# Both token tiles convolved in blocks of 256 columns, with D times x added by diagonal products, in a fused two-layer network

**Profile.** One profiled execution on the slowest core, in us unless ns is written; L12 is line 12 of the kernel. 1 busy time (PEld: TensorE's weight loads), 2 busy tenths in 40 slices (PEclk: granted clock), 3 DMA queues, 4 the chain that ended last, 5 costly groups with the idle time before them and its releaser, 6 DMA issues.

```text
span 259.1 us, 6144 instructions; the slowest of 8 cores (254.9 to 259.1 us)
## 1 busy us (share of the span) xinstructions
PE 230.7 (89%) x2315; PEld 182.6 (70%) x2315; DVE 178.4 (69%) x504; ACT 100.5 (39%) x235; POOL 69.1 (27%) x116
## 2 busy tenths in 40 slices
PE   6599797789986869799999998989899889999994
PEld 2387585689855557577879664567777479999993
DVE  1488867535579967413687677796978448997786
ACT  2445533233037657388322265554343122222220
POOL 1438963740047000002020333374531000000000
PEclk9869979999999979799999999999999999999999
DMA  6699900000000009100000002766775002870000
GB/s 155 164 292 275 311 21 4 1 0 3 0 0 3 2 29 325 40 4 3 0 3 1 0 4 59 252 242 196 271 270 186 0 0 67 278 266 4 4 0 20
DMA packets 6877, 24.31 MB, mean 94 GB/s; under 512 B 1344, under 2 KB 1600, under 8 KB 6336
## 3 DMA queue, kind: packets, MB, share of 16 engines
q1 hardware_dynamic: 6560, 22.43, 27.2%
q10 hardware_dynamic: 288, 1.49, 2.1%
HBM read 23.70 MB, written 0.13 MB: 92 GB/s over the span
## 4 chain that ended last, share of the span: by engine, by line
PE 72%; DVE 11%; issue 5%; POOL 5%; ACT 4%; DMA 2%; POOLq 0%; ACTq 0%; DVEq 0%
PE psum L809 67%; DVE area L1577 4%; PE psum L828 2%; DMA X<-in_x_dram 2%; DVE area L1737 1%; PE psum L950 1%; DVE H L1869 1%; ACT area L726 1%; POOL area L1960 1%; POOL area L2054 1%; POOL small_work L1906 1%; POOL area L1965 1%; PE psum L1064 1%; DVE area L1432 1%; DVE area L1561 1%
## 5 line engine op out<-in xcount | busy, mean ns | idle before, releaser
L809 PE MATMUL psum<-area 128*64 128x65 f32 (+7 forms) x1248 | 94.7, 265 | 6.5 <-ACT area L588 2.3
L809 PEld LDWEIGHTS psum<-area 128*64 128x64 f32 (+5 forms) x1248 | 78.3, 140 | 21.2 <-issue 5.8
L1906 POOL TENSOR_TENSOR small_work<-small_work,pw 128x1 f32<-128x1 f32 (+1 forms) x16 | 9.2, 577 | 91.5 <-DVE small_work L1352 85.7
L809 PE MATMUL psum<-identb 128*128 128x512 bf16 x69 | 20.8, 424 | 3.8 <-POOL identb L2123 2.0
L1577 DVE TENSOR_REDUCE area<-psum 128x2 f32<-128x512 f32 x32 | 19.9, 675 | 3.6 <-PE psum L809 3.5
L785 ACT ACTIVATE area<-psum 128x128 f32<-128x128 f32 x34 | 9.4, 278 | 33.4 <-PE psum L809 32.3
L636 ACT ACTIVATE area<-psum 128x512 f32<-128x512 f32 x32 | 17.5, 599 | 8.3 <-PE psum L809 8.3
L1869 DVE SCALAR_TENSOR_TENSOR H<-psum,area,H 128x256 f32<-128x256 f32 x32 | 15.5, 484 | 1.2
L809 PE MATMUL psum<-AT,w_mamba 128*128 128x128 f32 x128 | 15.6, 278 | 0.7 <-ACT AT L499 0.7
L1737 DVE TENSOR_REDUCE area<-psum 128x2 f32<-128x512 f32 x24 | 15.0, 681 | 1.7 <-PE psum L809 1.7
L726 ACT ACTIVATE area<-psum 128x512 f32<-128x512 f32 x24 | 12.6, 598 | 9.1 <-PE psum L809 9.1
(11 more groups left out here) (283 smaller groups left out, 376.3 us busy)
## 6 DMA issues: line engine op xcount, KB each, us to landing
area<-in_experts_dram SPq DMA_DIRECT2D x31, 384.0 KB, 4.6
w_mamba<-in_mamba_dram SPq DMA_DIRECT2D x1, 2816.0 KB, 14.9
w_mamba<-in_mom_dram SPq DMA_DIRECT2D x1, 2440.0 KB, 12.4
w_fexp<-in_fexp_dram SPq DMA_DIRECT2D x1, 2056.0 KB, 22.6
w_w_in<-in_w_in_dram ACTq DMA_DIRECT2D x1, 1288.0 KB, 9.0
w_w_in<-in_experts_dram SPq DMA_DIRECT2D x3, 384.0 KB, 4.6
w_ctx<-in_ctx_dram SPq DMA_DIRECT2D x1, 512.0 KB, 5.1
w_rot<-in_rot_dram SPq DMA_DIRECT2D x1, 512.0 KB, 15.8
```

The source lines that it names most:

```text
L809: return nc.tensor.matmul(out, lhsT, rhs, start=first, stop=last)
L1906: nc.gpsimd.tensor_tensor(out, base, pw[:, 0:out.shape[-1]], ALU.pow).then_inc(*K.step("pool", name))
```

**Starting point.**

| what | value |
| --- | --- |
| device time, median of 3 runs | 261.2 us |
| device time of the profiled execution | 260.85 us |
| its span on the slowest core (core 3) | 259.1 us |
| spans of the eight cores | 254.9 to 259.1 us |
| TensorE (PE) busy | 230.7 us, 89% |
| VectorE (DVE) busy | 178.4 us, 69% |
| ScalarE (ACT) busy | 100.5 us, 39% |
| GpSimd (POOL) busy | 69.1 us, 27% |
| chain that ended last, by engine | PE 72%, DVE 11%, issue 5%, POOL 5%, ACT 4%, DMA 2% |
| granted TensorE clock, 11 to 16 us and 16 to 20 us | 0.52 and 0.74 of full |
| granted TensorE clock, 20 to 28 us | 1.00 of full |

**Computes.**

```python
h = rmsnorm(hidden_states, norm1_w)
zxbcdt = h @ in_proj_w
z = zxbcdt[..., :D_INNER]                      # 512 channels
xBC = zxbcdt[..., D_INNER:D_INNER + CONV_DIM]  # 768 channels
dt = jax.nn.softplus(zxbcdt[..., -NHEADS:] + dt_bias)
xBC = jax.nn.silu(dw_causal_conv(xBC, conv_w, conv_b))   # 4 taps
...
y = ssd(xs, dt, A, Bm, Cm)                     # chunks of 128 tokens
y = y + D_param[None, None, :, None] * xs
y = rmsnorm(y * jax.nn.silu(z), mixer_norm_w)
h1 = res + y @ out_proj_w
h2 = rmsnorm(h1, norm2_w)
mlp = jax.nn.silu(h2 @ gate_w) * (h2 @ up_w) @ down_w
```

**Change tried.**

- The projection of x, B, C is made for both tiles at once, 256 columns to a matmul, in place of 128 (tile 0) and 131 (tile 1, with three columns computed again for the taps). z is made likewise, in two banks of two channel blocks.
- The taps, the SiLU and the z gate go over both tiles at once, on ScalarE (in the same form, not shown) and on VectorE. They leave the two tile streams and become `conv`, the head of the fourth stream.
- GpSimd makes four diagonal matrices of D, and TensorE adds D times x into the bank of `y` by four products for each tile. The four VectorE instructions for each tile that did it go, and the gate product reads the bank directly.
- The sums of squares go to a PSUM bank of their own, halfway through the output projection, and their mean is taken without waiting for the whole projection.
- The digits of `WEAVE` are new.

```diff
 WEAVE = dict(
-    tensor=("111221100101110110230220020210122011101000013002113230000000000000300000110100101100111000000111"
-            "10011010000000111100000011001011111011011111101111111101111001010101000011111101111000011111"),
-    vector=("231111100001101111220000010111210000111000001100132130000000000000000000011111111111111110111100"
-            "010100101001011111011011"),
-    scalar=("101111102120101110200002210110201101030031233000003011100100000010000001000000111111110111111111"
-            "0011010010011111110000110111"),
-    pool=("2222233331322220111000010101001101"))
+    tensor=("302313323311111100002222211001021211100000130021231300000000301000000001100000110011110100000001"
+            "0011101001100011010000011001011111011011111101111111101111001010110000011111101111000011111"),
+    vector=("333333330131211001021201111020001110000011001321300000000000000000001011111111111111110111000101"
+            "00110000111111010111"),
+    scalar=("333233302331131110022210111200110000321330000310011010000000010000100000011011111101111111110011"
+            "010100011111011000011111"),
+    pool=("2222323133322212110000010011001101"))
 
...
+        b.DD = view(1, 6144, [P, KI, P])
...
-        STREAM = ("mamba_conv", "mamba_ssd", "mamba_out", "rot_in", "rot_turn", "rot_max", "rot_heads", "rot_out",
+        STREAM = ("mamba_ssd", "mamba_out", "rot_in", "rot_turn", "rot_max", "rot_heads", "rot_out",
                   "low_rank", "mom_in")
...
-            streams = [parts(0, *STREAM), parts(1, *STREAM), parts(None, "context"), parts(None, "weights", "feature_map")]
+            streams = [parts(0, *STREAM), parts(1, *STREAM), parts(None, "context"), parts(None, "conv", "weights", "feature_map")]
...
@@ -849,22 +850,24 @@
                     last = times_rows(ps[:, i * MH:(i + 1) * MH], b.AT[:, :, own_of(i)], w_in[:, :, DI + NCH * P:])
                 last.then_inc(*K.step("tensor", "dt"))
 
-            def mamba_conv(i):
+            def conv():
+
+                def channels(ps, c, at):
+                    for k in range(KD):
+                        last = mm(ps[:, (c % 2) * T:(c % 2 + 1) * T], w_in[:, k, at + c * P:at + (c + 1) * P],
+                                  b.AT[:, k, :], k == 0, k == KD - 1)
+                    return last
 
                 for j in (2, 0, 1):
                     yield
-                    ps = take(("xbc", j, i), CONV_BANKS)
-                    for c in (2 * j, 2 * j + 1):
-                        for k in range(KD):
-                            last = mm(ps[:, (c % 2) * T:][:, 0:P + reach(i)], w_in[:, k, DI + c * P:DI + (c + 1) * P],
-                                      b.AT[:, k, i * P - reach(i):(i + 1) * P], k == 0, k == KD - 1)
-                    last.then_inc(*K.step("tensor", ("xbc", j, i)))
-                yield
-                ps = take(("z", i), EARLY_BANKS)
-                for c in range(KI):
-                    for k in range(KD):
-                        last = mm(ps[:, own_of(c)], w_in[:, k, own_of(c)], b.AT[:, k, own_of(i)], k == 0, k == KD - 1)
-                last.then_inc(*K.step("tensor", ("z", i)))
+                    ps = take(("xbc", j), CONV_BANKS)
+                    channels(ps, 2 * j, DI)
+                    channels(ps, 2 * j + 1, DI).then_inc(*K.step("tensor", ("xbc", j)))
+                for j in range(KI // 2):
+                    yield
+                    ps = take(("z", j), EARLY_BANKS)
+                    channels(ps, 2 * j, 0)
+                    channels(ps, 2 * j + 1, 0).then_inc(*K.step("tensor", ("z", j)))
 
             def mamba_ssd(i):
 
@@ -886,26 +889,30 @@
 
                 ps = take(("cb", i), EARLY_BANKS)
                 stay_warm(ps, "cb", i)
+                pe.wait_ge(*K.ready("vector", ("silu", KI // 2)))
                 for n, s in enumerate((i, 0)[:i + 1]):
-                    pe.wait_ge(*K.ready("vector", ("silu", KI, s)))
                     last = mm(ps[:, own_of(n)], b.XBC[:, KI, own_of(s)], b.XBC[:, KI + 1, own_of(i)])
                 last.then_inc(*K.step("tensor", ("cb", i)))
                 yield
-                pe.wait_ge(*K.ready("vector", ("silu", 0, i)))
                 ps = take(("xsT", i), EARLY_BANKS)
                 for c in range(KI):
+                    pe.wait_ge(*K.ready("vector", ("silu", c // 2)))
                     last = nc.tensor.transpose(ps[:, own_of(c)], b.XBC[:, c, own_of(i)], ident[:, :])
                 last.then_inc(*K.step("tensor", ("xsT", i)))
                 yield
 
+                pe.wait_ge(*K.ready("pool", "diagonals"))
+                ps = take(("y", i), EARLY_BANKS)
+                for c in range(KI):
+                    mm(ps[:, own_of(c)], b.DD[:, c, :], b.XBC[:, c, own_of(i)], c == 0, False)
+                yield
                 pe.wait_ge(*K.ready("vector", ("x_dt", 0)))
                 pe.wait_ge(*K.ready("vector", ("M", i)))
-                ps = take(("y", i), EARLY_BANKS)
                 for h in range(MH):
                     for n, (m, e) in enumerate(decays(i)):
                         s = 0 if m == "x" else i
                         last = mm(ps[MP * (h % 2):MP * (h % 2) + MP, own_of(h // 2)], b.XDT[:, s, h * MP:(h + 1) * MP],
-                                  e[:, h, :], n == 0, n == i)
+                                  e[:, h, :], False, h >= MH - 2 and n == i)
                 last.then_inc(*K.step("tensor", ("y", i)))
 
             def mamba_out(i):
@@ -913,13 +920,19 @@
                 pe.wait_ge(*K.ready("vector", ("gated", i)))
                 pe.wait_ge(*K.ready("pool", "mo_scaled"))
                 ps = take(("mo", i))
-                for k in range(KI):
-                    last = mm(ps[:, 0:D], b.YT[:, k, own_of(i)], w_mo[:, k, :], k == 0, k == KI - 1)
-
+                squares = take(("ss", i))
+
+                def projected(n):
+                    for k in range(n, n + KI // 2):
+                        last = mm(ps[:, 0:D], b.YT[:, k, own_of(i)], w_mo[:, k, :], k == 0, k == KI - 1)
+                    return last
+
+                projected(0)
                 pe.wait_ge(*K.ready("scalar", ("y_square", i)))
                 for k in range(KI):
-                    last = mm(ps[:, D:D + 1], b.SQ[:, k, own_of(i)], ones[:, 0:1], k == 0, k == KI - 1)
-                last.then_inc(*K.step("tensor", ("mo", i)))
+                    last = mm(squares[:, 0:1], b.SQ[:, k, own_of(i)], ones[:, 0:1], k == 0, k == KI - 1)
+                last.then_inc(*K.step("tensor", ("ss", i)))
+                projected(KI // 2).then_inc(*K.step("tensor", ("mo", i)))
                 yield
                 turn_rows(("h2T", i), b.H[:, i, :], K.ready("vector", ("h2", i)))
                 for j in range(KG // 2):
...
@@ -1411,45 +1424,46 @@
                 nc.vector.tensor_tensor(b.dA, b.dt, aneg.unsqueeze(1).broadcast_to([P, NT, MH]), ALU.mult).then_inc(
                     *K.step("vector", "dA"))
 
-            def taps(j, i):
-
-                ps = K.bank(("xbc", j, i))
-                dve.wait_ge(*K.ready("scalar", ("tap", 2 * j + 1, i)))
+            def taps(j):
+
+                ps = K.bank(("xbc", j))
+                dve.wait_ge(*K.ready("scalar", ("tap", 2 * j + 1)))
                 for n in range(1, TAPS):
                     if n > 1:
                         dve.wait_ge(*K.last("vector"))
                     for c in (2 * j, 2 * j + 1):
-                        begin = 0 if i else n
-                        at = (c % 2) * T + reach(i) - n
-                        x = b.XBC[:, c, i * P + begin:(i + 1) * P]
+                        x = b.XBC[:, c, n:T]
                         nc.vector.scalar_tensor_tensor(
-                            out=x, in0=ps[:, at + begin:at + P], scalar=cw[:, c, TAPS - 1 - n:TAPS - n], in1=x,
-                            op0=ALU.mult, op1=ALU.add).then_inc(
-                                *K.step("vector", ("conv", c, i) if n == TAPS - 1 else None, frees=("xbc", j, i)))
-
-            def silu_half(c, n, i):
-                dve.wait_ge(*K.ready("scalar", ("th", c, i)))
-                nc.vector.scalar_tensor_tensor(out=b.XBC[:, c:c + n, own_of(i)], in0=b.TH[:, c:c + n, own_of(i)],
-                                               scalar=1.0, in1=b.XBC[:, c:c + n, own_of(i)], op0=ALU.add,
-                                               op1=ALU.mult).then_inc(*K.step("vector", ("silu", c, i)))
-
-            def mamba_conv(i):
-                yield
-                taps(2, i)
...
@@ -1477,21 +1491,17 @@
             def mamba_out(i):
                 yield
                 dve.wait_ge(*K.ready("tensor", ("y", i)))
-                for c in range(KI):
-                    nc.vector.scalar_tensor_tensor(out=b.YT[:, c, own_of(i)], in0=b.XBC[:, c, own_of(i)],
-                                                   scalar=dcol[:, c:c + 1], in1=K.bank(("y", i))[:, own_of(c)],
-                                                   op0=ALU.mult, op1=ALU.add).then_inc(
```

(130 more changed lines are left out.)

4 lines of the change are left out of this document (removed).

**Effect.** The edit saved 1.4% of the run time.

The changed kernel takes 256.85 us (median of 4 runs, 256.38 to 257.51) against 261.16 us before (4 runs): ratio 0.986, 95% interval 0.982 to 0.990. The profiled execution took 256.38 us.

What follows compares the result with a forecast made beforehand. The stretch from 11 to 72 us was taken as close to bound by TensorE. Gaps closed, 5 us, plus clock, 1 us, minus diagonals, 1.9 us, gave about 4 us: 257.0 us, range 252.0 to 261.8 us.

Steps and rivals of the forecast that it cites:

- TensorE bounds the stretch, and only its idle time and the clock can be won: From 11 to 72 us TensorE is busy 54.39 of 61 us; only 6.6 us idle and the lowered clock's cost can be won.
- Wider projections save TensorE little: Projections on TensorE: 80 records of 131 columns or 40 of 256 take the same 9 to 10 us.
- VectorE reaches the decays and the gate 5 to 7 us earlier, and that closes the gaps: Relieved VectorE comes some 5 to 7 us earlier, closing about 5 of the 6.6 us of TensorE's gaps.
- The taps' saving of 4.9 us: VectorE's taps: 36 at about 0.345 us, 12.4 us, become 18 wider ones at 0.418 us, 7.5 us.
- The forecast's own parts, 4.9, 2.2 and 0.5 us: VectorE's relief: 4.9 us from taps, 2.2 us from additions of D times x, perhaps 0.5 us from sum-of-squares waits.
- The diagonals cost TensorE 1.9 us and relieve VectorE by 2.2 us: Diagonal products add 16 records on TensorE, about 1.9 us; VectorE's additions of D times x, 2.2 us, go.
- The clock wins back 1 us: Clock at 0.80 from 32 to 40 us costs 1.6 us; fewer gaps may win back 1 us.
- What follows starts earlier by that: Behind the stretch comes TensorE's own queue, which starts earlier by the summed gain, about 4 us.
- The way in which it was to end slower: Coarser steps or new order open 5 us gaps, diagonals cost 1.9 us: about 264.5 us; slower by over 1%, chance 0.11.

**Why the prediction was right, and in which step it was not.**

The forecast was 257.0 us, and the kernel took 256.85 us against 261.16 us before, 4.3 us less. The forecast's sum, 4.1 us, had three terms: 5 us of TensorE's idle time closed, 1 us of lowered clock won back, 1.9 us of diagonal products added. That the two numbers meet so closely is in part luck: the first block became 5.5 us shorter, not 4.1, and 1.2 us of that do not show in the time of the slowest core.

**Main cause.** TensorE no longer runs out of work in the first block. From the first transposes to the next block's first product it idled 7.07 us before and 1.95 us after. It takes two things together. VectorE makes the convolution's taps in 18 instructions of 256 columns in 7.95 us, instead of 36 of 128 columns in 11.1 us; and in the new order ScalarE makes the tanh of x as soon as these taps are done, and no longer behind the exponentials of tile 1's decays. SiLU and the z gates follow the tanh, and the first z gate frees the PSUM bank that TensorE needs for a product of these decays. It starts 18.2 us after the first transposes, and 21.5 us with the convolution in blocks of 128 in the same order. With the convolution narrow again in the new order the kernel took 262.0 us, with the new arithmetic in the old order 262.4 us, and with the old arithmetic in the new order 261.4 us, beside 262.1 us of before on that chip; none is faster than before. With VectorE's taps alone in blocks of 128, the gap on TensorE was back on the two cores whose clock could be compared (1.89 and 2.94 us), and the stretch as long as with the whole convolution in blocks of 128.

**TensorE bounds the stretch, and only its idle time and the clock can be won.** Right. Its busy time there moved only from 55.20 to 54.69 us while 5.1 us of idle time went.

**Wider projections save TensorE little.** Right: 40 records of 256 columns took 11.6 us in the changed kernel, 80 of 128 columns 12.1 us (8.34 plus 3.73) with the convolution narrow in the new order, each with part of them at low clock. Both are above the 9 to 10 us of the forecast, which priced none of them at the low clock.

**VectorE reaches the decays and the gate 5 to 7 us earlier, and that closes the gaps.** This is the step that failed, although the number came out. It credited the relief alone, and the order stood in the forecast only as a risk. The trace of before already spoke against it, core 3:

```profile
22.59 0.34 DVE L1425 SCALAR_TENSOR_TENSOR area<-psum,w_small,area 128x128 f32<-128x128 f32 x1
...
27.83 0.60 ACT L544 ACTIVATE area<-psum 128x512 f32<-128x512 f32 x1 [0.26 <-PE psum L809]
28.32 0.62 ACT L552 ACTIVATE area<-area 128x512 f32<-128x512 f32 x1
...
28.98 0.90 DVE L1432 SCALAR_TENSOR_TENSOR area<-area 128x512 f32<-128x512 f32 x1 [1.06 <-ACT area L552]
29.80 0.67 DVE L1450 SCALAR_TENSOR_TENSOR area<-area,psum 128x512 f32<-128x512 f32 x1
```

The last of tile 1's taps ends at 22.93 us. ScalarE comes to their tanh (L552) at 28.32 us, behind the last exponential of the decays (L544), which had waited for TensorE. VectorE then idles 1.06 us for it before SiLU and the z gate, and TensorE's gap of 1.85 us ends with that z gate. So faster taps had nothing to gain at this gap in the old order. The experiment with the new arithmetic in the old order shows the same: VectorE was done with its taps at 26.8 us, then waited 2.81 us for ScalarE, which had four exponentials queued first, and TensorE stood still for 3.91 us: 262.4 us. The order alone gave 261.4 us. The gain belongs to the pair. With both, VectorE ended the first tile's gate 29.9 us after the first transposes instead of 36.6 us, 6.7 us earlier.

**The taps' saving of 4.9 us.** Too large: it is 3.2 us (11.1 less 7.95). The mean duration of one instruction was taken as its cost, 345 ns at 128 columns, and for 256 columns the 418 ns of a neighbour, where the taps themselves then had a mean of 476 ns. Queued back to back they overlap, and come every 305 ns at 128 columns (10.97 us for 36, with the convolution narrow in the new order) and every 442 ns at 256. The Trainium skill, "Vector Engine (DVE) Microarchitecture Reference", "Measured stream behaviour on trn2", gives 1.04 ns per column and about 75 ns per instruction. The slope agrees, 137 ns for 127 columns, 1.08 ns each; the fixed part does not: what is left per instruction here, with one operand in PSUM and a wait for the pair before, is about 170 ns, and for this kernel the measurement decides. The forecast's own parts, 4.9, 2.2 and 0.5 us, also add up to 7.6 us, not to 5 to 7.

**The diagonals cost TensorE 1.9 us and relieve VectorE by 2.2 us.** Sized about right (2.23 us on TensorE), but it nets to nothing: with D back on VectorE the stretch took 56.8 instead of 56.6 us, and the kernel 255.9 us.

**The clock wins back 1 us.** Too small. Before, all eight cores fell to 0.57 or lower, in some stretch of 2 us, behind the gap of 1.85 us that ends between 29 and 31 us; on core 3 the three stretches of 2 us from 30 to 36 us read 0.93, 0.50 and 0.72, which costs 2 us times 0.07, 0.50 and 0.28, 1.7 us. After, no core is below 1.00 between 20 and 46 us. With the convolution narrow in the new order, the five cores that fell took 61.5 us to the next block. The three that did not took 59.3 us in the mean, and 59.7 us without the one whose clock had come up early at the start: a fall cost 1.8 to 2.2 us. The Trainium skill, "TensorE: Matmul & The Clock Gate", "What's actually happening", calls the lowered clock the default, which activity releases; the traces agree in so far as each fall in this stretch began in a gap of TensorE or behind one, and 1.00 came back while TensorE was busy.

**What follows starts earlier by that.** Right in the main. The lead is 5.5 us at the cross-attention (62.1 less 56.6, means of the cores), and in the mean of the eight cores it lasts to the end: their spans in the profiled executions are 257.1 us before and 251.8 us after. The metric is the slowest core, and there 4.3 us are left; later falls of the clock, not on every core alike, decide which core that is. The slowest after the change, core 2, stood still for 2.49 us before 99.48 us, for which the profile names no other engine, and its clock read 0.91, 0.50 and 0.91 in the three stretches of 5 us from 95 to 110 us, of which this is the middle one:

```profile
100.00:105.00 5.00, 5.00 (x51) 3.44 (x49) 1.79 (x5) 1.46 (x3) 0.00 (x0) 0.50 0.02 3
```

Cores 1 and 3 had no such fall there and ended 240.5 us after their first transposes, core 2 245.6 us. Before the change, seven cores had a fall between 90 and 110 us as well.

**The way in which it was to end slower.** Its 264.5 us do not come out of its own terms: gaps of 5 us and 1.9 us of diagonals on 261.2 us make 268.1 us. Neither gaps of that size nor a slower kernel came.

**Left open.** The bank for the squares was not tried alone. That the old order wastes the relief was shown for its digits, with the wide blocks put at tile 1's steps; another placement may do better. The narrow convolution was tried in the old order and in the new one only, and the new one was made for the wide blocks; another order may serve it better than both.

**What to carry to other kernels.**

When instructions on a helping engine are merged, look first at which engine's queue comes to the result next, and what stands ahead of it there: without a new order the relief turned into waits of 2.8 us on VectorE and 3.9 us on TensorE, and the new order without the relief gave nothing either. Price a gap on TensorE with its clock: where the clock fell behind a gap of 2 to 3 us, that cost about 2 us more. And take the cost of queued instructions from the spacing in the timeline, not from the mean duration of one.

**What was not expected of the hardware.**

Gaps of the same kind were followed by a fall of the clock on some cores and not on others, in one kernel and one execution: with VectorE's taps in blocks of 128 columns, a gap of 1.89 us on core 2 was followed by a clock of 0.63 and 0.51 in two stretches of 2 us behind it, and one of 2.94 us on core 3 by 1.00. With D times x back on VectorE, all eight cores had the same gap of 1.07 us, and three fell. In the kernel before, where the gap was 1.84 to 1.86 us, all eight fell. So a reading of one core does not tell what a gap costs, and the slowest core, which sets the time, is likely to be one that fell. And a wait can be put down to an engine that had no part in it: with the convolution narrow in the new order, the 2.2 us before a product of the decays were named after GpSimd, while, by the program's order of banks, the bank was the last thing missing, and VectorE had freed it 0.14 us before TensorE started.
